# A decoder layer on one core: an earlier k projection and inversion, split sums, later mixes, and a fourth gather buffer

### Which function is being tuned?

```python
# x: (16, 256, 256), ctx_768: (16, 256, 192)
x = layernorm(x + rwkv(x))           # position by position, decayed state
x = layernorm(x + cross_attention(x, ctx_768))   # 16 heads of 16
x = layernorm(x + moe(x))            # 16 experts, top 4 in 2 of 4 groups

# rwkv, x_prev = the position before (zeros at first):
k = (mu_k * x + (1 - mu_k) * x_prev) @ Wk.T      # v, r likewise
ek, ekv = exp(k), exp(k) * v
den = decayed sum of the earlier ek  + ek  * exp(u)
num = decayed sum of the earlier ekv + ekv * exp(u)
out = sigmoid(r) * num / den @ W_out.T

# moe: weights w of the four chosen experts, scaled to a sum of 1
routed = sum over chosen experts of w * (silu(x @ w1.T) * (x @ w3.T)) @ w2.T
out = routed + (silu(x @ w1_s.T) * (x @ w3_s.T)) @ w2_s.T
```

### Which lines change?

- TensorE: the k projection of `b` (`first_part(b, 0)`) stands in slot 4 in place of slot 5, and waits for the copied x1 instead of the copied q. The projection of q stands behind the first transposes of slot 5 and waits for the next position's `exp_k`; the v projection waits for the copied q.
- ScalarE: `exp_k` stands in slot 4 in place of slot 5.
- GpSimd: the state is updated ahead of `add_bo`; `sums` is split, the denominators (`sum_den`) in slot 4 and the numerators (`sum_num`) at the old place; `mixes` waits for the weighted product (`d_wkv`) of the position before.
- VectorE: the denominators are inverted in slot 5 in place of slot 7.
- End: the second epoch's gathers go round four buffers, the fourth lying in the tile `xb`; positions 13 and 14 are finished and stored ahead of the last position.

```diff
 COMBINED = [u + 2 for u in LOADED]
 HALF_AT = {u: j for j, u in enumerate(COMBINED)}
 WIDE = NT * EPOCHS[0].steps
+RING_OF = [j % AHEAD if j < WIDE else (j - WIDE) % (AHEAD + 1) for j in range(NT * DENSE)]
+USES = [RING_OF[:j].count(RING_OF[j]) for j in range(NT * DENSE)]
 WIDE_AT = {COMBINED[j] - 1: j for j in range(WIDE, NT * DENSE)}
 RSQRT_AT = {COMBINED[NT * l + 1] + 2: l for l in range(DENSE)}
 NORM_AT = {COMBINED[NT * (l + LATE)] + 1: l for l in range(DENSE - LATE)}
...
         yb = sb("yb", [P, 4, 2, D])
         yg = sb("yg", [P, AHEAD, TOPK + 1, D])
         shift = sb("shift", [P, 4, NT])
+        spread = xb[:, :, :, :].rearrange("p n b c -> p (n b c)")[:, 0:(TOPK + 1) * D].rearrange("p (k d) -> p k d", d=D)
         blank = yg[:, 0].rearrange("p k d -> p (k d)")[:, 0:ROW]
...
         s_last = sem("s_last")
         s_xb = [sem(f"s_xb{n}") for n in range(XBUFS)]
         s_yb = [sem(f"s_yb{n}") for n in range(4)]
-        s_yg = [sem(f"s_yg{n}") for n in range(AHEAD)]
+        s_yg = [sem(f"s_yg{n}") for n in range(AHEAD + 1)]
         g_dx = event("g_dx")
         g_dmix = event("g_dmix", 3)
         g_mix = event("g_mix", 3)
...
             return Sc[:, 0, 1, i % 2].rearrange("p (b t) -> p b t", b=2) if late(i) else hTb[:, :, :]
+        def gathered(j):
+
+            return yg[:, RING_OF[j]] if RING_OF[j] < AHEAD else spread
+
         def y_rows(i):
             return PT[:, i % 4] if late(i) else yb[:, i % 4]
...
                 if j == 0:
                     sp.wait_ge(s_pad, 16 * (len(EPOCHS) + E))
                     sp.wait_ge(s_fill, 16 * E)
-                if j >= AHEAD:
-                    sp.wait_ge(d_sum.sem, d_sum.at(j - AHEAD))
+                if USES[j]:
+                    sp.wait_ge(d_sum.sem, d_sum.at(max(n for n in range(j) if RING_OF[n] == RING_OF[j])))
+                elif RING_OF[j] == AHEAD:
+                    sp.wait_ge(a_dest.sem, a_dest.at(ROUTED - 1))
                 first = TOPK * (l * TOK + t * P)
                 sp.wait_ge(s_base, 16 * (l + 1))
-                sp.dma_start(yg[:, j % AHEAD, TOPK, :], Base[l][:, t, :]).then_inc(s_yg[j % AHEAD], 16)
-                sp.dma_start(yg[:, j % AHEAD, 0:TOPK, :], Yt[first:first + TOPK * P].rearrange("(p k) d -> p k d", k=TOPK)).then_inc(s_yg[j % AHEAD], 16)
+                sp.dma_start(gathered(j)[:, TOPK, :], Base[l][:, t, :]).then_inc(s_yg[RING_OF[j]], 16)
+                sp.dma_start(gathered(j)[:, 0:TOPK, :], Yt[first:first + TOPK * P].rearrange("(p k) d -> p k d", k=TOPK)).then_inc(s_yg[RING_OF[j]], 16)
             def store(l):
                 sp.wait_ge(a_norm.sem, a_norm.at(l))
...
                     slot(s, g)
             for u in TAILS:
                 tail(u)
+            for l in range(DENSE - LATE, DENSE):
+                store(l)
             sp.wait_ge(d_last.sem, 1)
             sp.dma_start(out[DENSE].rearrange("(t p) d -> p t d", p=P), stg[:, :, :]).then_inc(s_last, 16)
-            for l in range(DENSE - LATE, DENSE):
-                store(l)
             for p in range(OUTS):
                 sp.wait_ge(s_out[p], 16 * ((DENSE + OUTS - 1 - p) // OUTS))
             sp.wait_ge(s_last, 16)
...
                     if s == 0:
                         pe.wait_ge(s_wk, 16)
                     else:
-                        pe.wait_ge(a_q.sem, a_q.at(s - 1))
+                        pe.wait_ge(a_x1T.sem, a_x1T.at(s - 1))
                     pe.wait_ge(g_mix.sem, g_mix.at(s, 1))
                     proj(M, Wp[:, WK], mix[:, 0], ND).then_inc(p_kvr.sem, 1)
                 elif n == 1:
...
                         pe.wait_ge(s_att, 32)
                     pe.wait_ge(g_mix.sem, g_mix.at(s, 2))
                     pe.wait_ge(a_ek.sem, a_ek.at(s))
+                    if s:
+                        pe.wait_ge(a_q.sem, a_q.at(s - 1))
                     proj(M, Wp[:, WV], mix[:, 1], ND).then_inc(p_kvr.sem, 1)
                 elif n == 2:
                     pe.wait_ge(g_mix.sem, g_mix.at(s, 3))
...
             def project_q(s):
                 pe.wait_ge(a_x1T.sem, a_x1T.at(s))
+                if s + 1 < L:
+                    pe.wait_ge(a_ek.sem, a_ek.at(s + 1))
                 proj(M, Wp[:, WQ], x1T, ND).then_inc(p_q.sem, 1)
             def t_chunk(s, n):
...
                     scores(n + 2)
                 if A and g == 3:
                     context_k(a, 0)
+                if heads:
+                    turn_probs(n, 0)
                 if A and g == 5:
                     project_q(a)
-                if heads:
-                    turn_probs(n, 0)
                 if s in PLANS and g == 0:
                     count(PLANS[s])
                 if s == -1 and g == 0:
...
                     turn_plan(PLANS[s])
                 if T and g == 4:
                     t_chunk(t, 4)
-                if B and g == 5:
+                if B and g == 4:
                     first_part(b, 0)
                 if T and g == 6:
                     t_chunk(t, 6)
...
                     t_chunk(t, 3)
                 if T and g == 4:
                     t_chunk(t, 4)
+                if B and g == 4:
+                    exp_k(b)
                 if T and g == 5:
                     t_chunk(t, 5)
-                if B and g == 5:
-                    exp_k(b)
                 if T and g == 6:
                     t_chunk(t, 6)
...
                 total = acc[:, l % OUTS]
                 if t == 0 and l >= OUTS:
                     dve.wait_ge(s_out[l % OUTS], 16 * (l // OUTS))
-                y = yg[:, j % AHEAD]
-                dve.wait_ge(s_yg[j % AHEAD], 32 * (j // AHEAD + 1))
+                y = gathered(j)
+                dve.wait_ge(s_yg[RING_OF[j]], 32 * (USES[j] + 1))
                 if j < WIDE:
                     tt(y[:, 0:2, :], y[:, 0:2, :], y[:, 2:4, :], ALU.add).then_inc(d_wide.sem, 1)
                     dve.wait_ge(d_wide.sem, d_wide.at(j))
...
                     hidden(i)
                 if T and g == 5:
                     router(t, 0)
+                if B and g == 5:
+                    invert(b)
                 if T and g == 6:
                     router(t, 1)
                 if B and g == 6:
...
                     shared_sum(t)
                 if 0 <= s < L and g == 7:
                     t_chunk(s, 0)
-                if B and g == 7:
-                    invert(b)
             def tail(u):
                 i = u - START
...
                     shared_hidden(DENSE, LAST_T[u] - 5)
                 if u in LAST_T and LAST_T[u] == 8:
                     shared_sum(DENSE)
-                if u == SUMMED:
-                    sum_dense()
                 if u in HALF_AT:
                     combine(HALF_AT[u])
+                if u == SUMMED:
+                    for l in range(DENSE - LATE, DENSE):
+                        finish(l)
+                    sum_dense()
             for s in STEPS:
                 for g in range(8):
...
             for u in TAILS:
                 tail(u)
             norm(6, 0, stg, stg, d_last)
-            for l in range(DENSE - LATE, DENSE):
-                finish(l)
         @block.gpsimd
...
                 now, before = xTs[:, s % 2], xTs[:, 1 - s % 2]
                 if s:
                     pool.wait_ge(p_kvr.sem, p_kvr.at(s - 1))
+                    pool.wait_ge(d_wkv.sem, d_wkv.at(s - 1))
                 pool.tensor_tensor(dx, now, before, ALU.subtract).then_inc(g_dx.sem, 1)
                 pool.wait_ge(g_dx.sem, g_dx.at(s))
                 for m in range(3):
...
                     pool.wait_ge(g_dmix.sem, g_dmix.at(s, m + 1))
                     pool.tensor_tensor(mix[:, m], mix[:, m], before, ALU.add).then_inc(g_mix.sem, 1)
-            def sums(s):
-
+            def sum_den(s):
                 pool.wait_ge(a_ek.sem, a_ek.at(s))
-                pool.wait_ge(d_ekv.sem, d_ekv.at(s))
+                if s:
+                    pool.wait_ge(d_wkv.sem, d_wkv.at(s - 1))
                 by = eu[:, :].rearrange("p (j a) -> p j a", a=1).to_broadcast([P, ND, TOK])
                 pool.tensor_tensor(den, ek, by, ALU.mult).then_inc(g_den.sem, 1)
                 pool.wait_ge(g_den.sem, g_den.at(s, 1))
                 pool.tensor_tensor(den, den, Sd, ALU.add).then_inc(g_den.sem, 1)
+
+            def sum_num(s):
+
+                pool.wait_ge(d_ekv.sem, d_ekv.at(s))
+                if s:
+                    pool.wait_ge(p_wout.sem, p_wout.at(s - 1))
+                by = eu[:, :].rearrange("p (j a) -> p j a", a=1).to_broadcast([P, ND, TOK])
                 pool.tensor_tensor(num, ekv, by, ALU.mult).then_inc(g_den.sem, 1)
                 pool.wait_ge(g_den.sem, g_den.at(s, 3))
                 pool.tensor_tensor(num, num, Sn, ALU.add).then_inc(g_den.sem, 1)
...
                     rsqrt(1, t)
                 send(s - 2, 1)
                 pairs(3)
+                if A and a + 1 < L:
+                    state(a)
                 if A:
                     add_bo(a)
                 pairs(4)
```

(10 more changed lines are left out.)

### What does the profiler show before the change?

One profiled execution on the slowest core, in us unless ns is written; L12 is line 12 of the kernel. 1 busy time (PEld: TensorE's weight loads), 2 busy tenths in 40 slices (PEclk: granted clock), 3 DMA queues, 4 the chain that ended last, 5 costly groups with the idle time before them and its releaser, 6 DMA issues.

```text
span 1136.2 us, 21749 instructions
## 1 busy us (share of the span) xinstructions
PE 1003.7 (88%) x6580; PEld 767.1 (68%) x6580; DVE 770.1 (68%) x1631; ACT 687.3 (60%) x2182; POOL 640.1 (56%) x683
## 2 busy tenths in 40 slices
PE   3779989989898988987989889888899999999995
PEld 2456666667666666765767666666778888887784
DVE  2378787797977978779797887976432222355586
ACT  1187766766667566665766667677345565566633
POOL 5565476466765567665476664322355555566654
PEclk9799999999999999998999999999999999999998
DMA  9622253333443331111311111021344555588766
GB/s 254 217 86 85 80 159 122 120 100 104 146 140 115 105 104 56 40 51 52 108 45 50 46 38 39 28 67 51 112 126 129 152 157 149 165 261 273 249 190 196
DMA packets 97871, 135.38 MB, mean 119 GB/s; under 512 B 11202, under 2 KB 83553, under 8 KB 97760
## 3 DMA queue, kind: packets, MB, share of 16 engines
q1 hardware_dynamic: 84704, 101.53, 29.8%
q0 software_dynamic: 13056, 32.47, 7.8%
HBM read 61.91 MB, written 76.23 MB: 122 GB/s over the span
## 4 chain that ended last, share of the span: by engine, by line
PE 50%; DVE 26%; issue 11%; ACT 6%; POOL 3%; DMA 2%; SPq 1%; another core or an unknown queue 0%; DVEq 0%; POOLq 0%; ACTq 0%
PE bM L564 8%; DVE Sc L1298 7%; PE four L817 6%; PE bT L817 6%; PE four L858 5%; PE four L743 4%; PE bT L578 4%; DVE wkv L1275 4%; PE bU L709 3%; PE bO L779 2%; ACT QT L1030 2%; DVE st L1213 2%; DVE nmx L1300 2%; ACT Sc L1038 2%; PE four L799 1%
## 5 line engine op out<-in xcount | busy, mean ns | idle before, releaser
L1038 ACT ACTIVATE Sc<-Sc,nmx 128x256 f32<-128x256 f32 x512 | 252.8, 500 | 29.2 <-DVE nmx L1300 29.2
L1046 ACT ACTIVATE PT<-bT 128x512 f32<-128x512 f32 x256 | 150.9, 589 | 153.2 <-PE bT L578 152.4
L1298 DVE TENSOR_SCALAR Sc<-four 128x1024 f32<-128x1024 f32 x128 | 156.1, 1219 | 106.2 <-PE four L743 92.3
L1694 POOL DMA_INDIRECT Yt<-PT,dests x150 | 149.3, 996 | 107.3 <-issue 57.9
L578 PE MATMUL bT<-idn,Sc 128*128 128x128 f32 x1024 | 167.1, 287 | 20.2 <-ACT PT L1046 17.6
L578 PEld LDWEIGHTS bT<-idn,Sc 128*128 128x128 f32 x1024 | 116.1, 144 | 94.9 <-issue 57.1
L1300 DVE TENSOR_REDUCE nmx<-Sc 128x4 f32<-128x1024 f32 x128 | 156.2, 1220 | 4.4
L1677 POOL DMA_INDIRECT Xs<-x,slots x120 | 119.9, 999 | 35.2 <-issue 18.3
L564 PE MATMUL bM<-mix,Wp 128*128 128x256 f32 x384 | 99.2, 403 | 30.5 <-POOL mix L1632 8.6
L1613 POOL TENSOR_TENSOR rstd<-vpe,mhalf 128x2 f32<-128x2 f32 x48 | 35.5, 739 | 127.4 <-DVE vpe L1221 127.4
L564 PEld LDWEIGHTS bM<-mix,Wp 128*128 128x128 f32 x384 | 72.5, 199 | 48.1 <-issue 28.4
(11 more groups left out here) (217 smaller groups left out, 2056.7 us busy)
## 6 DMA issues: line engine op xcount, KB each, us to landing
Xs<-yg SPq DMA_DIRECT2D x16, 1768.0 KB, 8.2
xb<-Xs SPq DMA_DIRECT2D x152, 136.0 KB
yg<-Yt SPq DMA_DIRECT2D x30, 512.0 KB
W<-w SPq DMA_DIRECT2D x4, 1152.0 KB, 11.5
xTs<-xT SPq DMA_DIRECT2D x16, 256.0 KB, 3.2
x<-x SPq DMA_DIRECT2D x16, 256.0 KB, 2.9
Base<-stg SPq DMA_DIRECT2D x15, 256.0 KB
yg<-Base SPq DMA_DIRECT2D x30, 128.0 KB
```

The costliest lines, as they stand in the source:

```text
L1038: last = fn(Sc[:, n % 3, m, t, :], Sc[:, n % 3, m, t, :], ACT.Exp, bias=nmx[:, n % 3, m, t:t + 1], accum_out=rs[:, s % 2, t, h:h + 1])
L1046: fn(flat(PT[:, h % RING]), bT[:, :], ACT.Copy).then_inc(a_pt.sem, 1)
L1298: ts(Sc[:, n % 3].rearrange("p m t k -> p (m t k)"), flat(score_banks(n)), CLAMP, -CLAMP, ALU.min, ALU.max).then_inc(d_clip.sem, 1)
L1694: pool.indirect_dma_start(Yt, bass.IndirectOffsetOnAxis(ap=dests[:, i % IDS, b:b + 1], axis=0), y_rows(i)[:, b, :], None, bounds_check=SPA ...
```

### What were the times without the change?

| what | value |
|---|---|
| time, median of three runs | 1133.65 us |
| profiled execution's own time | 1138.07 us |
| its span | 1136.2 us |
| TensorE matmuls busy | 1003.7 us (88%) |
| VectorE busy | 770.1 us (68%) |
| ScalarE busy | 687.3 us (60%) |
| GpSimd busy | 640.1 us (56%) |
| mean granted TensorE clock | 0.966 of full speed |
| chain that ended last: TensorE, VectorE, issue | 50%, 26%, 11% of the span |

### Did it help?

Change in run time: -3.3%.

The kernel after took 1094.01 us (median of four runs, 1093.05 to 1097.09) beside 1132.62 us before: a ratio of 0.9666, 95% interval 0.9637 to 0.9695, or 38.6 us less.

The account below looks back on a forecast made before the run. TensorE, nearly full in sixteen attention steps, was taken to regain only its waits: 1133.65 - 20 (steps) - 3 (fourth buffer) - 1 (stores) = 1109.65, rounded to 1110 us, range 1095 to 1127.

Parts of the forecast that it names:

- held up the clips and norms at the turn of a step: Turn of an attention step: VectorE's inversions, 3.31 us, stand ahead of product, clips and norms; earlier it idles 4.66 us.
- TensorE can take back no more than its own waits: Attention steps: gain capped at TensorE's waits, 37.5 us on clips and x2 and 7.3 us on the copied q.
- 45% of 44.8 us of waits: Sixteen attention steps: about 20 us regained, since other work ends some gaps and q now waits for k's exponential.
- the 3.3 us of the inversions: Turn of a step: with the inversions moved to the earlier hole, VectorE reaches the next clips about 3.3 us sooner.
- the later mixes should cost little: GpSimd's mixes in the steps: starting later costs little because GpSimd has the time; no size given.
- 3 us for the fourth buffer: End: chain waits twice for gathers, 4.42 and 5.15 us; earlier transfers, sharing one bandwidth, gain 3 us.
- 1 us for the stores: End: storing positions 13 and 14 ahead of the last takes work from behind the last norm, about 1 us.
- the way to a slower kernel: Slots 5 and 6: late GpSimd sum delays inversion and clips, 0.7 us net per step, 1145 us; slower overall 0.07.

### Why was the prediction wrong in size and right in kind?

**The main cause.** Moving VectorE's two inversions (3.3 us) out of the turn of a step into a hole in slot 5 made the kernel 3.3% faster. With this move and what it needs (the earlier k projection and the split sums), and the mixes, the buffers and the stores as before, the kernel took 1094.96 us beside 1135.27 us before; with everything but this move it took 1120.76 us beside 1130.38 us; and with neither this move nor the wait of the mixes 1137.9 us beside 1130.38 us. Part of a step's gain is shorter waits of TensorE (1.77 us of 4.0), the rest (2.23 us) the same matmuls at a higher granted clock.

**Right: where the time lies.** The prediction said that VectorE, working in order, held up the clips and norms at the turn of a step while it idled in slot 5. The step fell from 47.8 to 44.0 us, the inversions now fill that hole, and the chain that ended last went from 26% VectorE to 5%.

**Wrong: "TensorE can take back no more than its own waits".** This is the step that failed. I took TensorE's busy time as given and counted 45% of 44.8 us of waits, 20 us. Over the two profiles TensorE's idle time fell by 17.5 us, near that count; its busy time, whose fall I had put at nothing, fell by 23.4 us with the same 6580 matmuls (3.8 us of it in a pause told under Open). In a step of the kernel before, its waits for VectorE, 1.44 and 0.47 us with four transposes between them, were followed by about 3.4 us at a granted clock of 0.50 (1.2 GHz); 16 score matmuls took 2.09 us there and take 1.15 us at 1.00 (2.4 GHz). With the wait of 1.44 us filled by 12 useless transposes the kernel before ran 13 us faster, and with the inversions put back steps of the same program took 45.3 us at a clock of 1.00 and 46.9 us at 0.96, with equal idle time. So a fall of the clock cost about 1.6 us a step here, on top of the 1.9 us of waits ahead of it. The clock was in front of me: the page gave a mean of 0.966, and score matmuls at a mean of 442 ns (404 ns after). The Trainium skill, "TensorE: Matmul & The Clock Gate", section "HAM oscillation — how this bites in real kernels", tells of a matmul kernel whose waits for DMA between groups of matmuls put every next group at half clock. This trace agrees with its 0.50 behind the two waits; but the waits that the page draws are of about 3 to 5 us, and here 1.44 and 0.47 us came before the fall.

**Wrong: the time that VectorE gets back.** I counted the 3.3 us of the inversions. The weighted product behind them shrank as well, from 1.32 + 1.57 us to 0.63 + 0.69 us, because it no longer falls into GpSimd's mixes. With the inversions back at the turn but the mixes held behind the product, it kept the short lengths; with the mixes not held back it took 1.11 + 1.57 us. So the next clip comes about 4.8 us sooner behind the small inversion. The Trainium skill, "SBUF — State Buffer", section "Who interferes with whom", says that a VectorE instruction with two inputs in SBUF contends with a GpSimd instruction that reads SBUF. The two lengths of the product agree.

**Right by luck: "the later mixes should cost little".** Without the wait of the mixes for the product the kernel took 1093.62 us beside 1130.38 us, the same ratio. The reason that I gave, spare time on GpSimd, is only half of it. With the inversions early the product ends before GpSimd reaches its mixes, so the wait has nothing to hold back; with the inversions late it keeps the mixes out of the product and is worth 1.6% (1137.9 us without it and 1120.76 us with it).

**Wrong: 3 us for the fourth buffer.** From the first late gather to the end it was 47.6 us before and 47.0 us after, and 46.9 to 50.5 us over all seven kernels, without order by the number of buffers. I read waits for transfers in the chain, 4.42 and 5.15 us, as time to be had. With four buffers they are gone from the chain, and VectorE's own work, which sums the halves in turn with the last position's hidden layers, has taken their place.

**About right, but too small for the times to show: 1 us for the stores.** I forecast that storing positions 13 and 14 ahead of the last would take their work from behind the last norm. From the start of that norm to the end it was 5.6 us before and is 3.7 us after, while a gap in the chain just ahead of it grew from 1.28 to 2.25 us: about 0.9 us are left.

**Not counted: the start.** The first position is finished at 150.1 us and not at 140.0 us: before the steps overlap, the new waits seem to stand one behind the other. What I had named as the way to a slower kernel, the early inversion waiting for GpSimd's sum, shows here and only here: 13.9 us in three waits of VectorE, against 2.7 us in two before. With the mixes not held back the first position was finished at 145.6 us, and with the inversion late as well at 141.7 us. These are single profiles, and the times do not separate them.

**Open.** Of the 40.9 us between the two spans, 6.2 us lie in the stretch behind the attention (58.9 to 52.7 us). The kernel without the early inversion and without the wait of the mixes has 52.6 us there too, and the one with the filled wait 54.0 us, so the inversions did not do it. In the profile of before ScalarE stands 4.4 us there, waiting for something that the trace does not name; TensorE then runs short of work, and its granted clock falls to 0.50 for about 3.4 us. Of the 6.2 us, 3.8 us are TensorE's busy time, at a mean clock of 0.94 in place of 1.00. None of the other six profiles has this pause. What ScalarE waited for, and whether it happens in other executions of the kernel before, is not settled.

### What carries over to other kernels?

Before you cap a gain by the waits of a busy TensorE, look at the granted clock right behind each wait: if it falls, the wait is worth more than its length, and filling it with useless matmuls is a quick test of how much. When a VectorE instruction moves, look at what its neighbours ran beside, since those with two inputs in SBUF can change their length with their place: here the product took twice as long beside GpSimd's mixes. A wait in the chain for a transfer is worth only what the next engine in line leaves of it.

### What did the runs show of the hardware?

- The granted clock fell to 0.50 for about 3.4 us behind a wait of 1.44 us and one of 0.47 us with four transposes between; 12 transposes of 1.47 us in all in the first gap kept it at 1.00.
- It can fall every second time: with the inversions put back, seven steps in a row came by turns at mean clocks of 1.00 and 0.96, with 4.33 and 4.34 us of idle TensorE in the first two.
- VectorE instructions with two operands in SBUF took 2.1 and 2.3 times as long beside GpSimd's mixes: 1.32 us in place of 0.63 us and 1.57 us in place of 0.69 us for 128x512 in fp32. A 128x32 one in the router went from a median of 0.19 us to 1.01 us in the kernel after, where GpSimd's sum of the denominators now runs beside it: one of them started 0.07 us behind a GpSimd product of 1.04 us and ended with it.
